# Two spreads ahead of the last feed-forward product, the end of the attention steps reordered, narrow products on strips, the group loop written out

**Trace summary.** How to read it: one execution, slowest core, us unless ns; L and a number is a source line. 1 busy time by engine, 2 the same in 40 slices (tenths; PEclk the granted TensorE clock), 3 DMA queues, 4 the chain that set the end, 5 groups by cost and what they waited for, 6 DMA issues and landing times.

```text
span 597.5 us, 7097 instructions
## 1 busy us (share of the span) xinstructions
PE 472.3 (79%) x2168; PEld 292.8 (49%) x2168; DVE 421.4 (71%) x764; ACT 231.3 (39%) x405; POOL 252.9 (42%) x256
## 2 busy tenths in 40 slices
PE   1696564899877979989778879799689877678973
PEld 0223112345426757536346766346257755347962
DVE  3446985884999955984999928966999827327741
ACT  3023022336244454256514436074433532464531
POOL 1043642052556640247756620456766500264442
PEclk9979765989989999989989989999989989699986
DMA  9402000201000010102100010112000001000000
GB/s 322 148 1 53 1 5 0 70 2 53 0 1 0 2 59 1 35 9 78 38 0 2 1 58 0 35 35 88 0 0 0 0 18 36 1 35 2 0 2 35
DMA packets 9356, 18.30 MB, mean 31 GB/s; under 512 B 1328, under 2 KB 5744, under 8 KB 9328
## 3 DMA queue, kind: packets, MB, share of 16 engines
q1 hardware_dynamic: 8240, 14.56, 7.6%
q10 hardware_dynamic: 1088, 3.41, 1.5%
HBM read 12.72 MB, written 2.10 MB: 25 GB/s over the span
## 4 chain that ended last, share of the span: by engine, by line
PE 32%; issue 25%; DVE 20%; POOL 13%; ACT 5%; DMA 1%; POOLq 1%; DVEq 0%; SPq 0%; ACTq 0%
PE bank L964 11%; POOL xm L355 6%; POOL SA L349 5%; PE bank L974 5%; DVE SA L706 3%; DVE SA L701 3%; PE bank L957 3%; PE bank L1169 3%; PE bank L1052 2%; DVE tj L686 2%; PE bank L985 2%; DVE xm L735 1%; PE bank L1162 1%; DVE xmx L862 1%; PE bank L1012 1%
## 5 line engine op out<-in xcount | busy, mean ns | idle before, releaser
L349 POOL TENSOR_TENSOR SA<-SA,rT 128x512 f32<-128x512 f32 x64 | 91.8, 1442 | 66.7 <-DVE SA L706 60.1
L706 DVE TENSOR_TENSOR_SCAN SA<-wS,SA 128x512 f32<-128x512 f32 x64 | 94.0, 1469 | 2.5
L355 POOL TENSOR_TENSOR xm<-xm,nmx 128x512 f32<-128x512 f32 x64 | 66.7, 1043 | 48.6 <-DVE nmx L740 45.0
L964 PE MATMUL bank<-xm,Wt 128*128 128x512 f32 (+1 forms) x144 | 72.5, 633 | 7.4 <-DVE tj L686 5.5
L471 ACT ACTIVATE xm<-xm 128x512 f32<-128x512 f32 x64 | 40.4, 631 | 91.2 <-POOL xm L355 90.8
L1052 PE MATMUL bank<-Vd,xm 128*128 128x18 f32 x512 | 66.0, 263 | 11.7 <-DVE On L749 11.7
L1052 PEld LDWEIGHTS bank<-Vd,xm 128*128 128x128 f32 x512 | 63.9, 196 | 21.9 <-issue 21.2
L333 POOL TENSOR_TENSOR xm<-tj,xs 128x512 f32<-128x512 f32 x24 | 27.8, 1178 | 107.2 <-DVE tj L686 85.9
L1027 PE MATMUL bank<-kd,qd 128*128 128x256 f32 x256 | 70.7, 401 | 2.8 <-ACT qd L590 2.8
L735 DVE TENSOR_TENSOR xm<-bank,mt 128x512 f32<-128x512 f32 x64 | 43.5, 679 | 21.5 <-PE bank L1027 21.1
L1027 PEld LDWEIGHTS bank<-kd,qd 128*128 128x128 f32 x256 | 47.3, 197 | 8.9 <-ACT qd L590 4.0
(11 more groups left out here) (126 smaller groups left out, 753.7 us busy)
## 6 DMA issues: line engine op xcount, KB each, us to landing
xt<-x SPq DMA_DIRECT2D x5, 512.0 KB, 3.6
ct<-ctxT SPq DMA_DIRECT2D x4, 512.0 KB, 3.4
hid<-x SPq DMA_DIRECT2D x4, 512.0 KB, 3.4
Wt<-wpack ACTq DMA_DIRECT2D x1, 1856.0 KB, 12.5
out<-x SPq DMA_DIRECT2D x3, 512.0 KB, 2.6
Wt<-wpack ACTq DMA_DIRECT2D x1, 1024.0 KB, 7.8
mt<-mask SPq DMA_DIRECT2D x8, 128.0 KB, 2.6
xn<-sx SPq DMA_DIRECT2D x8, 128.0 KB, 3.0
```

The lines of the kernel that those rows point to most:

```text
L349: eng.tensor_tensor(at, at, rT[:, (t // Q) % 2, :, :], MUL).then_inc(q_pr, 1)
L355: eng.tensor_tensor(dx[:, t % 2, :, :], sc[:, t % 2, :, :], nmx[:, t % 3, :].unsqueeze(2).to_broadcast([P, 8, L]), ADD).then_inc(q_dx, 1)
L706: eng.tensor_tensor_scan(at.rearrange(fl), wS[:, h, :, :].rearrange(fl), at.rearrange(fl), 0.0, MUL, ADD).then_inc(d_sc, 1)
L964: i = mm(o, lhs(kh), rhs(kh), start=(kh == 0), stop=(kh == 1))
```

**Old kernel.**

| | before |
|---|---|
| median of 3 runs | 603.05 us |
| the profiled execution, its own time | 599.35 us |
| its span | 597.5 us |
| mean granted TensorE clock, share of full speed | 0.914 |
| TensorE matmul busy | 472.3 us (79%) |
| TensorE weight load busy | 292.8 us (49%) |
| VectorE busy | 421.4 us (71%) |
| GpSimd busy | 252.9 us (42%) |
| ScalarE busy | 231.3 us (39%) |

**Task.**

```python
xa = ln(x); sx = previous token - xa                     # shift in time
xxx = tanh((xa + sx * maa_x) @ maa_w1)                   # 5 groups of DM = 32
xk, xw, xv, xr, xg = xa + sx * (maa_stack + xxx @ maa_w2)
w = exp(-exp(time_decay + tanh(xw @ td_w1) @ td_w2))     # DD = 64
r, k, v, g = xr @ Wr.T, xk @ Wk.T, xv @ Wv.T, silu(xg @ Wg.T)
# for each time step: out = r (u*k*v + s);  s = k*v + w*s
x1 = x + (group_norm(out) * g) @ Wo.T
xc = ln(x1); sx2 = previous token - xc
x = x1 + sigmoid((xc + sx2*fr) @ Wfr.T) * (square(relu((xc + sx2*fk) @ Wfk.T)) @ Wfv.T)

q, k, v = x @ Wq + bq, ctx @ Wk + bk, ctx @ Wv + bv      # 32 heads, 8 key heads, width 8
out = ln(softmax(q k / sqrt(8) + mask) v @ Wo + bo + x) * gamma + beta
```

**Change tried.**

- TensorE: `spread(a, 0)` and `spread(a, 1)` stand before both products with Wfv, no longer between them. VectorE: `recur(a, 0)` stands before `mixed(0)`, and `recur(a, 1)` before `mixed(1)`.
- End of `part_two`: `head_variance` goes from step 16 to the end of step 17, `turn_input` from the start to the end of step 16; on ScalarE `probs(a, 14)` stands before `half_out(r, 1)`.
- Products with few output rows (32 of w1, 64 of td1) write the two halves of their 512 columns on two strips of columns of the array; products with few input rows (32 of w2b, 64 of td2) read them as two strips of rows, with a wait between two turns. The tanh of their results covers twice the partitions and half the columns.
- The loop over groups 2 and 3 is written out on every engine.

```diff
-        hw = h1a[0:DD, :]
+        hw = h1a[:, 0:T // 2]
...
+        TURN, VARY = 16,17
...
-            with sp.Fori(2, G) as g:
+            for g in range(2, G):
...
-                    eng.activation(h1b[:, :], bank[H1[1]][0:DM, :], ACT.Tanh).then_inc(a_h1, 1)
+                    eng.activation(h1b[:, :], bank[H1[1]][0:2 * DM, 0:T // 2], ACT.Tanh).then_inc(a_h1, 1)
...
-                    eng.activation(hw, bank[TD1][0:DD, :], ACT.Tanh).then_inc(a_hw, 1)
+                    eng.activation(hw, bank[TD1][:, 0:T // 2], ACT.Tanh).then_inc(a_hw, 1)
...
+                if a is not None:
+                    probs(a, NST - 2)
                 if r is not None:
                     half_out(r, 1)
                 if a is not None:
-                    for t in range(NST - 2, NST):
-                        probs(a, t)
+                    probs(a, NST - 1)
...
-                if c is not None:
-                    mixed(0)
                 if a is not None:
                     dve.wait_ge(a_k, a * 2 + 2)
                     recur(a, 0)
                 if c is not None:
+                    mixed(0)
+                if a is not None:
+                    recur(a, 1)
+                if c is not None:
                     mixed(1)
                 if a is not None:
-                    recur(a, 1)
                     recur(a, 2)
...
+            def strips(o, rows, lhs, src, sig):
+
+                for kh in range(2):
+                    for i in range(2):
+                        m = mm(as_time(o[rows * i:rows * i + rows, 0:T // 2]), lhs(kh), src[:, kh, i * (GB // 2):(i + 1) * (GB // 2), :],
+                               start=(kh == 0), stop=(kh == 1), skip_group_check=True)
+                m.then_inc(sig, 1)
+
+            def from_strips(n, banks, rows, weights, src, done, sig):
+
+                for turn_ in range(2):
+                    for h in range(2):
+                        i = h ^ turn_
+                        at = slice(i * (T // 2), (i + 1) * (T // 2))
+                        if turn_ and h == 0:
+                            pe.wait_ge(done, n * 2 + 2)
+                        mm(bank[banks[h]][:, at], weights[rows * i:rows * i + rows, h * P:h * P + P], src[rows * i:rows * i + rows, :],
+                           start=True, stop=True).then_inc(sig if turn_ else done, 1)
...
+                if end == 10:
+                    pe.wait_ge(d_tj, g * 10 + 6)
+                    from_strips(g, (0, 1), DM, w2bt, h1b, p_w2, p_xx)
...
-                    channels(as_time(bank[H1[1]][0:DM, :]), lambda kh: W("w1", kh, P, DM), lambda kh: xmx[:, kh, :, :], p_h1)
+                    strips(bank[H1[1]], DM, lambda kh: W("w1", kh, P, DM), xmx, p_h1)
...
-                    channels(as_time(bank[TD1][0:DD, :]), lambda kh: W("td1", kh), lambda kh: xm[1][:, kh, :, :], p_td1)
+                    strips(bank[TD1], DD, lambda kh: W("td1", kh), xm[1], p_td1)
...
-                    for h in range(2):
-                        mm(b(TD2[h]), td2t[:, h * P:h * P + P], hw, start=True, stop=True).then_inc(p_td2, 1)
+                    from_strips(a, TD2, DD, td2t, hw, p_d2, p_td2)
...
+                if a is not None:
+                    spread(a, 0)
+                    spread(a, 1)
+                if c is not None:
                     pe.wait_ge(a_kk, c * 2 + 2)
                     for i in range(2):
                         tokens(FVB[i], tok(cb[:, :, :, :].rearrange("p h b l -> p h (b l)"), i), "Wfv", p_fv)
-                        if a is not None:
-                            spread(a, i)
...
                     elif r is not None:
-                        if t == NST:
-                            head_variance(r)
-                            turn_input(r + 1)
-                        else:
+                        if t > NST:
                             keys(r, t - NST - 1, a)
...
+                    if r is not None and t == TURN:
+                        turn_input(r + 1)
+                    if r is not None and t == VARY:
+                        head_variance(r)
```

More of the change, by code:

```diff
@@ L69, in xattn_kernel @@
         w2at = sb("w2at", [P, E])
-        w2bt = sb("w2bt", [DM, E])
-        td2t = sb("td2t", [DD, E])
+        w2bt = sb("w2bt", [2 * DM, E])
+        td2t = sb("td2t", [P, E])
         vt = sb("vt", [P, 2, len(VECS)])
@@ L101, in xattn_kernel @@
         h1a = sb("h1a", [P, T])
-        h1b = sb("h1b", [DM, T])
+        h1b = sb("h1b", [2 * DM, T // 2])
         tj = sb("tj", [P, 2, GB, L])
         xm = [sb(f"xm{j}", [P, 2, GB, L]) for j in range(5)]
-        hw = h1a[0:DD, :]
+        hw = h1a[:, 0:T // 2]
         wS = sb("wS", [P, 2, GB, L])
@@ L193, in xattn_kernel @@
         d_const, d_set, d_one = sem("d_const"), sem("d_set"), sem("d_one")
+        p_w2, p_d2 = sem("p_w2"), sem("p_d2")
         d_bn = [sem(f"d_bn{k}") for k in range(3)]
@@ L406, in _ @@
             part_two(1, 0)
-            with pool.Fori(2, G) as g:
+            for g in range(2, G):
                 part_one(g, g - 1, g - 2)
@@ L627, in _ @@
             part_two(1, 0)
-            with act.Fori(2, G) as g:
+            for g in range(2, G):
                 part_one(g, g - 1, g - 2)
@@ L763, in min_c @@
             def min_c(g):
-                return G * 16 if isinstance(g, int) else (g + 2) * 16
+                return min(G, g + 2) * 16
             def head_variance(c):
@@ L936, in _ @@
             part_two(1, 0)
-            with dve.Fori(2, G) as g:
+            for g in range(2, G):
                 part_one(g, g - 1, g - 2)
@@ L980, in small_products @@
                     j, h = XXX[n]
-                    if n >= 4:
+                    if 4 <= n < 8:
                         pe.wait_ge(d_tj, g * 10 + n - 3)
                     q = slice(DM * j, DM * j + DM)
-                    w, a = (w2at[q, h * P:h * P + P], h1a[q, :]) if j < 4 else (w2bt[:, h * P:h * P + P], h1b[:, :])
-                    mm(b(n % 4), w, a, start=True, stop=True).then_inc(p_xx, 1)
+                    if j < 4:
+                        mm(b(n % 4), w2at[q, h * P:h * P + P], h1a[q, :], start=True, stop=True).then_inc(p_xx, 1)
+                if end == 10:
+                    pe.wait_ge(d_tj, g * 10 + 6)
+                    from_strips(g, (0, 1), DM, w2bt, h1b, p_w2, p_xx)
             def spread(g, t):
@@ L1185, in part_one @@
                         tokens(FVB[i], tok(cb[:, :, :, :].rearrange("p h b l -> p h (b l)"), i), "Wfv", p_fv)
-                        if a is not None:
-                            spread(a, i)
                 if a is not None:
-                    if c is None:
-                        spread(a, 0)
-                        spread(a, 1)
                     pe.wait_ge(a_k, a * 2 + 2)
@@ L1254, in _ @@
             part_two(1, 0)
-            with pe.Fori(2, G) as g:
+            for g in range(2, G):
                 part_one(g, g - 1, g - 2)
@@ L1333 @@
         "w2a": l0["maa_w2"][:4].reshape(P, E),
-        "w2b": l0["maa_w2"][4],
-        "td2": l0["td_w2"],
+        "w2b": np.tile(l0["maa_w2"][4], (2, 1)),
+        "td2": np.tile(l0["td_w2"], (2, 1)),
         "vecs": np.stack([v[n].reshape(2, P).T for n in VECS], axis=2),
```

**Estimate beforehand.** The prediction took the kernel as bound by different engines in turn. Ends 9 us, strips 6 us plus 3 us in group 0, first recurrences 3 us: 21 us, 582 us; with 2 us kept back, 584 us, range 576 to 594 us.

**After the run.** Change in run time: -3.3%.

| | before | after |
|---|---|---|
| median | 603.64 us (4 runs, 600.54 to 604.78) | 582.19 us (4 runs, 581.24 to 583.21) |
| ratio to before, 95% interval | | 0.967 (0.964 to 0.9701) |
| the profiled execution, its own time | 599.35 us | 583.21 us |
| its span | 597.5 us | 581.4 us |
| mean granted TensorE clock | 0.914 | 0.903 |

The kernel became 3.3% faster. Ratios leave out executions more than 1.5% above the fastest of their kernel; there were three, all of the ten with nothing but the first recurrences moved, whose median of 602.73 us still has them.

What follows compares the result with a forecast made beforehand.

Steps and rivals of the forecast that it cites:

- The term for the ends: End of the attention steps: head variance and other products fill TensorE's 3.02 us wait for ScalarE's square; 3.0 us three times, 9 us.
- The term for the strips: Narrow products: td1 and td2 on strips give about 2 us a group over three groups, all four about 3 us in group 0.
- TensorE sets the pace: Around td1 and td2 TensorE was taken as the limiting engine, so strips there save about 2 us a group, 6 us.
- The term for the first recurrences: Before the first mixing VectorE idles 7.49 us; the first recurrence fills part of it, about 1 us a group, 3 us.
- The way to the other side: GpSimd holds the recurrence back 2 us a group and strips gain nothing: 600 us; chance of within 1% was 0.07.
- The loop: Loop over groups 2 and 3 written out: the prediction gave it nothing.
- the 2 us that it kept back: Reserve for waits that move, taking the forecast from 582 us to 584 us.

**Why the prediction was right, and where its sum was not.**

**What the time came from.** The main cause is the new order at the end of the attention steps on TensorE. There it used to stand idle 3.02 us for a square that ScalarE makes late, while the turn of the next input, two key products and the last steps stood behind. With the head variance moved behind them the stretch from the last `less_max` (the last step of the attention on GpSimd) to the next group's start fell from 13.38 and 13.76 us to 9.06 and 9.07 us, and by 4.5 us at the third such place: 13.5 us, where the two profiled spans lie 16.1 us apart. The rest of that sum is 3.8 us from the first recurrences and 1.1 us between a group's start and its product with Wfk, less 0.7 us at the start of group 1, 1.3 us in the attention steps and 0.3 us at the end. The kernel before with nothing but TensorE's part of this change took 592.0 us (ratio 0.9831, 0.9787 to 0.9875), and with ScalarE's part too 593.61 us (0.9866, 0.9822 to 0.991); ScalarE's half carries none of it, since the copy it moves forward is in time in either order (left behind, the copy ends at 353.41 us, and TensorE comes to the values that need it at 354.63 us).

**The term for the ends was right in kind and too small.** The prediction took 3.0 us for each end, the idle time. With nothing but the end changed it measured 4.2 us, and 4.3 to 4.7 us in the changed kernel, where the loop's edges are gone too. In the 3 us behind 3.02 us of idle time (end of group 2) the granted clock was 0.50, so that the head variance took 1.08 us instead of 0.65 and the transposes 1.97 instead of 1.07. The step that failed was to price idle time of TensorE at its own length. The Trainium skill, in "TensorE: Matmul & The Clock Gate", section "HAM oscillation — how this bites in real kernels", says that idle gaps in TensorE's work, when they are long enough, send it back to half speed. By that rule, the trace agrees at this place, with 0.50 behind the gap and 1.00 where there is none.

**Why the medians moved by 21 us and the spans by 16.** The low clock behind the old gap ends sooner or later: in the kernel before it was over before the first key product, and in one end or more of three kernels that kept the old order the same product took 3.66 to 3.76 us instead of 1.96, the end up to 16.47 us. The eight new ends behind groups 1 and 2 that were profiled are within 9.06 and 9.56 us. One set of 19 runs of the kernel before spread from 598.99 to 605.33 us, the shortest at a mean clock of 0.914 and the longest at 0.901; the profiled one, another run, was at 0.914 and took 599.35 us. The new order takes this surcharge away as well. Of the 5 us between the two differences 1.0 us is that the profiled execution of after is the longest of its four; that the surcharge accounts for the other 4.3 us is argued from these traces, not measured.

**The term for the strips was too large.** The prediction put 2 us a group on them and 3 us on group 0, 9 us in all, since TensorE sets the pace around td1 and td2. With nothing but the narrow products on strips the kernel took 599.49 us (0.995, 0.9924 to 0.9976), some 3 us less; in its trace 1.1 to 1.5 us went in each of three groups and 1.1 us in group 0. The products did shrink as forecast, td1 from 12.4 to 6.1 us in all. But behind td1 stand transposes of tiles that ScalarE finishes only some 1.4 us after td1 now ends, and these transposes follow its tiles, 1.87 us instead of 1.09. The clock isn't the reason: in group 2 of the changed kernel, at a granted clock of 1.00, TensorE waited 0.91 us for the first tile and the transposes took 1.82 us. From td1's start to the product behind them it is 3.7 us instead of 4.5 us (376.10 to 379.79, 385.86 to 390.35), so that 1.7 us off td1 are worth 0.8 us. td2, 1.50 us instead of 1.98, gave 0.5 us, not 0.75 us. The step that failed was "TensorE sets the pace": one engine being busy on the path doesn't say that nothing else is due just behind. The Trainium skill, in "TensorE: Matmul & The Clock Gate", section "Measured speedup vs the span model", gives a speed-up of 3.07 for four row strips. By that rule, the trace agrees that strips overlap: four products on row strips took 1.14 us where two plain ones of td2 took 1.98 us, 3.5 times as fast for each.

**The low clock moved.** In the changed kernel TensorE's product with Wo in group 2 ran at the lower clock and took 6.51 us instead of 3.72 us, and from group 2's start to Wfk it took 33.54 us, 0.3 us more than before, in spite of the strips. Changed kernel, two stretches of group 2, columns as above:

```profile
...
242.00:246.00 4.00, 3.73 (x7) 1.80 (x7) 3.27 (x5) 0.00 (x0) 1.96 (x2) 0.63 0.26 102
246.00:250.00 4.00, 4.00 (x11) 3.12 (x10) 2.97 (x6) 0.00 (x0) 1.52 (x2) 0.51 0.00 0
...
```

The start of this stage is as slow (28.0 to 28.3 us from group 2's start to the copy of xc, before 26.51) in all four kernels with the new end, and 26.2 to 26.7 us in the four with the old one. So it is a price of the new end at this place, 1.5 to 1.8 us, and the prediction didn't name it. Why the clock falls here stays open: in the kernel with nothing but the end changed the idle times just ahead, 0.82 and 0.27 us, are those of before, where the clock stayed at 1.00.

**The term for the first recurrences was right in the trace.** 1 us a group was forecast, and from Wfk to the first `maxima` 1.3, 1.2 and 1.3 us went. On the kernel before alone it had no measurable effect (602.73 us, 0.9985, 0.9953 to 1.0016), and in its profiled execution the old ends were 3.7 us longer than in the trace of before, as much as its stages gave (3.4 us). With nothing but the narrow products on strips it was the same, 5.1 us in the stages and 5.0 us back at the old ends. With the new end in place strips and first recurrences together are worth 6 to 8 us: the kernel with the end, the strips, the first recurrences and the old loop took 586.07 us (0.9734), the one with the end alone 593.61 us (0.9866). That the old ends swallow the rest is read from one trace each, and is not shown apart. The way to the other side that the prediction named, GpSimd holding the recurrence back by 2 us a group, didn't come: the stage became shorter in all three groups.

**The loop** was given nothing, and written out alone it gave nothing (603.35 us, 1.0006, 0.9977 to 1.0034). Put back into the changed kernel it took 586.07 us, some 4 us more by the ratios, of which its edges explain 0.7 us. What the rest is stays open.

That the forecast of 584 us was met to 2 us is luck in part: errors of size cancelled. The ends were forecast at 9 us and traced at 13.5 us, the strips forecast at 9 us and traced at 5.1 us where they stood alone. Two costs that the prediction didn't name, 1.7 us at the first end and 1.5 to 1.8 us in group 2, are more than the 2 us that it kept back.

**What to carry to other kernels.**

Price an idle gap of TensorE at its length and at the slower work behind it, and look for such gaps first: moving one late consumer behind independent work gave more here (some 10 us) than putting four products on strips (3 us). Before a shortened product is counted, look at what the next instruction on that engine waits for, and when that is ready. And where a clock step can fall here or there, judge a part by its stage in the trace as well as by its time alone; alone, a gain of 3.4 us in the stages was hidden in a spread of 6.5 us (597.18 to 603.70 us).

**What the runs showed that was not expected.**

- The first end, where no attention is under way, became longer. From the square to the next start it took 4.68 us instead of 2.99 us (98.95 to 103.63, 99.93 to 102.92), because the head variance now waits behind a key product, and the next group's first steps on ScalarE stand behind its root.
- A load that is not touched moved the start. The load of the row vectors (`rows`) landed 5.3 us after its issue in the changed kernel, 7.0 us in the changed kernel with the loop and 4.9 us in the kernel before with nothing but the strips. In the five traces with the smaller loads of w2b and td2 it was 7.1 to 9.0 us. At 9.0 us it delayed ScalarE's first affine step from 12.17 to 13.36 us. No run shows why it lands later.
